# TensorE makes the first-layer dot products of groups two and three; those of group four move into the first step

### Which function is being tuned?

```python
h = jnp.maximum(_layernorm(x, axis=-1), 0.0)
for l in range(3):                                   # on h, called x here
    si = x @ attn_w[l, :d]; sj = x @ attn_w[l, d:]
    scores = si[:, :, None] + sj[:, None, :] + attn_b[l]
    scores = jnp.where(scores >= 0, scores, 0.2 * scores)
    scores = jnp.where(mask, scores, -jnp.inf)       # mask: adjacency or diagonal
    attn = jax.nn.softmax(scores, axis=-1)
    agg = jnp.einsum('bij,bjd->bid', attn, x)
    h = layernorm(x + agg, g1[l], beta1[l])
    ff = jax.nn.gelu(h @ W1[l] + b1[l], approximate=False) @ W2[l] + b2[l]
    x = layernorm(h + ff, g2[l], beta2[l])
return x_in + x
```

### What does the change do?

In the prologue the dots of groups two and three are made on TensorE: `transpose_x` turns the group's features into PSUM (`F`), `copy_xT` on ScalarE copies them into `G`, `dots_pe` multiplies them with the two attention vectors (`aT`, a new small load), and `take_s` on VectorE copies the 8 results for each token. The fourth group's dots stay on VectorE, now in the first step, and its scores are built from PSUM by `scores` like those of the first three groups, no longer through DRAM. The orders of the loads, of the prologue and of the first step are laid out anew on every engine; `first_body` replaces VectorE's first step. `exps`, `copy_eT`, `features` and the load of the Gelu table move on ScalarE. From the second step on, ScalarE and TensorE each have one call a chunk earlier (`copy_eT`, `transpose_e`).

```diff
             load_aw(0, s_const)
             load_adj(0)
             sp.dma_start(ab[:, :], attn_b.partition_broadcast(P)).then_inc(s_ab, 16)
+            sp.dma_start(aT[:, :, :].rearrange("p a k -> p (a k)"), attn_w[0].rearrange("(c p) -> p c", p=P),
+                         allow_slow_non_contiguous=True).then_inc(s_at, 16)
             sp.dma_start(W1raw[:, :, :], W1[0].rearrange("(k p) f -> p k f", p=P)).then_inc(s_w1raw, 16)
-            sp.dma_start(W2raw[:, :, :], W2[0].rearrange("(c p) d -> p c d", p=P)).then_inc(s_w2raw, 16)
             load_x(2)
             load_adj(1)
+            sp.dma_start(W2raw[:, :, :], W2[0].rearrange("(c p) d -> p c d", p=P)).then_inc(s_w2raw, 16)
             for dst, src in ((g1c, g1), (be1c, beta1), (b1c, b1)):
                 sp.dma_start(dst[:, :, :], src.rearrange("l (k p) -> p l k", p=P),
                              allow_slow_non_contiguous=True).then_inc(s_const2, 16)
             load_x(3)
+            load_adj(2)
             load_rows(0, s_rows)
             load_aw(1, s_rows)
             load_rows(1, s_rows)
-            load_adj(2)
...
+
+            def copy_xT(n, rows_x, xT):
+
+                act.wait_ge(xt_psum, n)
+                after(act, s_psum, n - 1)
+                nc.scalar.copy(xT[:, :, :], rows_x[:, :, :]).then_inc(xt_copied, 1)
 
             def normalise1(n, rt=r):
 
...
             features(0)
             features(1)
             w1_hi_part(0, 0, KH)
+            copy_xT(1, F[:, 0, :, :], G)
             exps(0)
             copy_eT(0)
             w2_hi_part(0, 0, KH)
             exps(1)
+            features(2)
             copy_eT(1, U)
-            nc.scalar.activation(warm[:, :], epsc[:, :], ACT.Gelu)
             normalise1(0, xin)
+            copy_xT(2, F[:, 0, :, :], G)
             act.wait_ge(s_const2, 16 * CONSTS2)
             for k in range(KD):
                 act.wait_ge(ht_psum, k + 1)
@@ -521,19 +536,32 @@
                     act.wait_ge(ht_first, 1)
                 nc.scalar.activation(Hhi[0][:, k, :], F[:, 1, k, :], ACT.Identity, bias=be1c[:, 0, k:k + 1],
                                      scale=g1c[:, 0, k:k + 1]).then_inc(h_act, 2)
-            features(2)
+            nc.scalar.activation(warm[:, :], epsc[:, :], ACT.Gelu)
+            features(3)
 
             def body(l, i, p):
                 n, nxt, far, last = at(l, i, 0), at(l, i, 1), at(l, i, 2), at(l, i, 3)
                 for c in range(KH):
                     gelu(n, l, c)
                     start = l == 0 and isinstance(i, int) and i == 0
-                    if c == 1 and start:
-                        features(3)
+                    if start:
+                        if c == 2:
+                            normalise1(nxt)
+                        if c == 3:
+                            affine_h(nxt, 0, 1)
+                        if c == 4:
+                            exps(far)
+                        if c == 5:
+                            copy_eT(far)
+                        if c == 6:
+                            features(4)
+                        if c == KH - 1:
+                            exps(last)
+                        continue
                     if c == 1:
                         if last_of_layer(l, i):
                             w1_hi_part(l + 1, 0, 2)
-                        if first_of_layer(l, i) and not start:
...
                             op1=ALU.mult, accum_out=sij[:, g, a * GPI + q:a * GPI + q + 1]).then_inc(dots_done, 1)
 
 
+            def take_s(n, rows_s):
+
+                dve.wait_ge(s_psum, n)
+                nc.vector.tensor_scalar(sij[:, n, :].rearrange("p (a q) -> p a q", a=2),
+                                        rows_s.rearrange("p (q a) -> p a q", a=2), 1.0, None,
+                                        ALU.mult).then_inc(dots_done, 2 * GPI)
+
             def statistics0(n):
                 if isinstance(n, int) and n < HEAD:
...
             mask(0)
             big_mask(0)
             scores(0, T)
-            dots(1, 1, 0)
-            copy_s(1, 1, 1, 0)
             mask(1)
             big_mask(1)
+            take_s(1, F[:, 1, 1, 0:2 * GPI])
+            copy_s(1, 1, 1, 0)
+            statistics0(2)
+            dve.wait_ge(in_bn, GPI * 3)
+            aggregate0(2)
+            scores(1, U)
+            minus_mean(2)
             reciprocal(0)
-            scores(1, U)
             residual(0, 0, xin)
             statistics1(0, xin)
             dve.wait_ge(bn1, GPI)
             aggregate1(0)
-            w1_lo(0, 0, 2)
-            statistics0(2)
-            w1_lo(0, 2, 4)
-            dve.wait_ge(in_bn, GPI * 3)
-            aggregate0(2)
+            w1_lo(0, 0, 4)
             w1_lo(0, 4, KH)
-            mask(2)
-            big_mask(2)
-            minus_mean(2)
-            dve.wait_ge(s_const2, 16 * CONSTS2)
-            first_h()
             statistics0(3)
             dve.wait_ge(in_bn, GPI * 4)
             dve.wait_ge(in_nmr, 3)
             aggregate0(3)
-            reciprocal(1)
-            residual(1, 1)
-            dve.wait_ge(mv1_done, GPI)
-            statistics1(1)
-            dve.wait_ge(bn1, GPI * 2)
-            dve.wait_ge(rs1_steps, 2)
-            aggregate1(1)
-            w2_lo(0, 0, 2)
-            dots(2, 2, 0)
+            mask(2)
+            big_mask(2)
+            dve.wait_ge(s_const2, 16 * CONSTS2)
+            first_h()
+            take_s(2, U[:, 1, 0:2 * GPI])
             copy_s(2, 2, 0, 0)
             minus_mean(3)
-            mask(3)
+            w2_lo(0, 0, 2)
+            reciprocal(1)
+
+            def first_body(rows_s):
+
+                residual(1, 1)
+                dve.wait_ge(mv1_done, GPI)
+                statistics1(1)
+                dve.wait_ge(bn1, GPI * 2)
+                dve.wait_ge(rs1_steps, 2)
+                aggregate1(1)
+                split_g(0, 1)
+                w2_lo(0, 2, 4)
+                scores(2, rows_s)
+                split_g(0, 2)
+                dots(3, 3, 0)
+                copy_s(3, 3, 1, 0)
+                mask(3)
+                split_g(0, 3)
+                statistics0(4)
+                dve.wait_ge(in_bn, GPI * 5)
+                dve.wait_ge(in_nmr, 4)
+                aggregate0(4)
+                w2_lo(0, 4, KH)
+                big_mask(3)
+                dve.wait_ge(s_rows, 16 * ROWS)
+                add_rows(0)
+                add_rows(1)
+                split_g(0, 4)
+                dve.wait_ge(cb_ready, 2)
+                h_rows(0, 0, 0, xin)
+                minus_mean(4)
+                reciprocal(2)
+                scores(3, rows_s)
+                split_g(0, 5)
+                mask(4)
+                split_g(0, 6)
+                h_rows(1, 1, 0)
 
             def body(l, i, p):
                 n, nxt, far, last, prev = at(l, i, 0), at(l, i, 1), at(l, i, 2), at(l, i, 3), at(l, i, -1)
                 new = input_group(l, i, 4)
-                start = l == 0 and isinstance(i, int) and i == 0
+                if l == 0 and isinstance(i, int) and i == 0:
+                    first_body(F[:, 1, :, :])
+                    return
                 for c in range(KH):
                     if c == 3 and prev is not None:
                         dve.wait_ge(bn2, GPI * (prev + 1))
...
             def keep_busy(count):
 
                 for at_ in range(count):
-                    nc.tensor.transpose(F[:, 0, 0, (at_ % GPI) * P:(at_ % GPI + 1) * P], ident[:, :], ident[:, :])
+                    nc.tensor.transpose(F[:, 1, 0, (at_ % GPI) * P:(at_ % GPI + 1) * P], ident[:, :], ident[:, :])
+
+            def transpose_x(n, rows_x):
+                pe.wait_ge(x0_done, GPI * (n + 1))
+                for k in range(KD):
+                    for q in range(GPI):
+                        last = nc.tensor.transpose(rows_x[:, k, q * P:(q + 1) * P], xs[:, n, q, k * P:(k + 1) * P], ident[:, :])
+                last.then_inc(xt_psum, 1)
+
+            def dots_pe(n, rows_s, xT):
+
+                pe.wait_ge(s_at, 16)
+                pe.wait_ge(xt_copied, n)
+                for q in range(GPI):
+                    for k in range(KD):
+                        last = nc.tensor.matmul(rows_s[:, 2 * q:2 * q + 2],
+                                                xT[:, k, q * P:(q + 1) * P], aT[:, :, k],
+                                                start=(q == 0 and k == 0), stop=(q == GPI - 1 and k == KD - 1))
+                last.then_inc(s_psum, 1)
 
             sj_rows(0, T)
-            keep_busy(24)
+            transpose_x(1, F[:, 0, :, :])
+            keep_busy(16)
+            dots_pe(1, F[:, 1, 1, 0:2 * GPI], G)
+            sj_rows(1, U)
+            keep_busy(8)
             transpose_e(0)
-            sj_rows(1, U)
             pe.wait_ge(t_ready, GPI)
             aggregate(0, 0)
             keep_busy(16)
             transpose_e(1, U)
+            transpose_x(2, F[:, 0, :, :])
             pe.wait_ge(r_done, GPI)
             aggregate(1, 1)
```

(61 more changed lines are left out.)

### Where does the old version spend its time?

How to read it: one execution, slowest core, us unless ns; L and a number is a source line. 1 busy time by engine, 2 the same in 40 slices (tenths; PEclk the granted TensorE clock), 3 DMA queues, 4 the chain that set the end, 5 groups by cost and what they waited for, 6 DMA issues and landing times.

```text
span 1273.4 us, 26883 instructions
## 1 busy us (share of the span) xinstructions
PE 1235.3 (97%) x7940; PEld 1117.2 (88%) x7940; DVE 1153.7 (91%) x2988; ACT 1061.3 (83%) x1938; POOL 573.9 (45%) x536
## 2 busy tenths in 40 slices
PE   4789999999999999999999999999999999999997
PEld 3678898888899989999999999998999999999996
DVE  7899999999999899989998999899989998998766
ACT  5689899898988898888888888888888888888853
POOL 1334445444544444445344434443555555455543
PEclk9899999999999999999999999999999999999999
DMA  7112111111200004000000000000111121112112
GB/s 205 60 42 59 35 34 41 58 33 33 92 9 9 10 18 121 9 8 17 8 8 8 17 8 9 15 12 10 43 49 42 43 72 50 41 55 61 42 34 83
DMA packets 58187, 51.05 MB, mean 40 GB/s; under 512 B 13456, under 2 KB 51216, under 8 KB 58128
## 3 DMA queue, kind: packets, MB, share of 16 engines
q1 hardware_dynamic: 44880, 38.17, 10.0%
q10 hardware_dynamic: 13248, 12.16, 3.5%
HBM read 41.83 MB, written 8.48 MB: 40 GB/s over the span
## 4 chain that ended last, share of the span: by engine, by line
PE 73%; DVE 11%; issue 9%; POOL 3%; ACT 2%; DVEq 1%; DMA 0%; ACTq 0%; POOLq 0%
PE F L1038 32%; PE U L1013 32%; PE T L988 5%; PE T L997 3%; DVE junk L594 1%; DVE Glo L710 1%; PE T L981 1%; DVE st L606 1%; DVE xs L757 1%; POOL Hlo L372 1%; POOL rs L354 1%; DVE xs L749 1%; DVE st L699 1%; POOL Glo L377 1%; DVE r L692 1%
## 5 line engine op out<-in xcount | busy, mean ns | idle before, releaser
L1038 PE MATMUL F<-W2hi,Ghi 128*128 128x256 f32 x1536 | 443.6, 289 | 5.8 <-DVE Glo L710 5.8
L1038 PE MATMUL F<-W2lo,Ghi 128*128 128x256 f32 x1536 | 429.5, 280 | 0.0
L1038 PE MATMUL F<-W2hi,Glo 128*128 128x256 f32 x1536 | 429.1, 279 | 0.0
L501 ACT ACTIVATE G<-U,b1c 128x512 f32<-128x512 f32 x384 | 264.5, 689 | 156.3 <-PE U L1013 152.5
L377 POOL TENSOR_TENSOR Glo<-G,Ghi 128x512 fp32r<-128x512 f32 x96 | 134.9, 1405 | 417.6 <-ACT Ghi L503 417.6
L1038 PEld LDWEIGHTS F<-W2hi,Ghi 128*128 128x128 f32 x1536 | 290.3, 189 | 22.3 <-issue 8.7
L1038 PEld LDWEIGHTS F<-W2lo,Ghi 128*128 128x128 f32 x1536 | 290.4, 189 | 12.9
L1038 PEld LDWEIGHTS F<-W2hi,Glo 128*128 128x128 f32 x1536 | 290.1, 189 | 0.0
L710 DVE TENSOR_TENSOR Glo<-G,Ghi 128x512 fp32r<-128x512 f32 x288 | 199.4, 693 | 85.1 <-ACT Ghi L503 84.8
L503 ACT ACTIVATE Ghi<-U,b1c 128x512 fp32r<-128x512 f32 x384 | 263.6, 686 | 0.0
L1013 PE MATMUL U<-Hhi,W1hi 128*128 128x512 f32 x768 | 244.7, 400 | 2.6 <-ACT Hhi L522 2.6
(11 more groups left out here) (86 smaller groups left out, 1811.0 us busy)
## 6 DMA issues: line engine op xcount, KB each, us to landing
t<-sj_dram ACTq DMA_DIRECT2D x45, 256.0 KB, 3.2
xs<-in_x_dram SPq DMA_DIRECT2D x16, 512.0 KB, 4.3
xin<-in_x_dram SPq DMA_DIRECT2D x15, 512.0 KB, 3.8
out_dram<-xs SPq DMA_DIRECT2D x15, 512.0 KB, 4.6
adjin<-in_adj_dram SPq DMA_DIRECT2D x16, 256.0 KB, 2.8
W1raw<-in_L_gnn_W_dram SPq DMA_DIRECT2D x3, 1024.0 KB, 9.6
W2raw<-in_L_gnn_W_dram SPq DMA_DIRECT2D x3, 1024.0 KB, 12.0
rows<-in_L_gnn_attn_w_dram SPq DMA_DIRECT2D x3, 256.0 KB, 6.5
```

What stands on the lines that cost most here:

```text
L501: nc.scalar.activation(G[:, c % 2, :], U[:, c % 2, :], ACT.Gelu, bias=b1c[:, l, c:c + 1]).then_inc(gelu_done, 1)
L1038: last = nc.tensor.matmul(F[:, p, b, d0:d0 + D], g[:, toks], w[:, c, :], start=(c == 0 and q % PER == 0 and at_ == 0), stop=(c == KH - 1 a ...
```

### How long did it take before?

| | before |
| --- | --- |
| time, median of 3 | 1275.88 us |
| profiled execution, its own time | 1275.52 us |
| its span | 1273.4 us |
| TensorE busy | 1235.3 us (97%) |
| VectorE busy | 1153.7 us (91%) |
| ScalarE busy | 1061.3 us (83%) |
| GpSimd busy | 573.9 us (45%) |
| chain that ended last | PE 73%, DVE 11%, issue 9% |
| mean granted TensorE clock | 0.991 |

### Faster or slower?

New time over old: 1.0071, so slower.

The changed kernel takes 1285.92 us, median of 5 (1282.51 to 1286.13), against 1275.97 us of the kernel before (1274.69 to 1277.02): slower by 10 us, ratio 1.0071 (1.0056 to 1.0086). The profiled execution took 1286.02 us, with a span of 1283.9 us.

The account below looks back on a forecast made before the run. The prediction took TensorE to bound the kernel from the second step on and VectorE to set the first step's end; 3.9 + 2.1 = 6.0 us saved gave 1275.9 - 6.0 = 1269.9 us, range 1267.0 to 1273.5 us.

Parts of the forecast that it names:

- The step that failed: From the second step on: TensorE bounds the kernel, busy all 25.00 us between 100 and 125 us; no changed pace stated.
- Its sum: From first step to kernel end: between 4 and 8 us of the gain survives, likeliest 3.9 + 2.1 = 6.0 us.
- The chance of 0.05 for slower: Whole kernel: chance 0.05 of being slower by over 0.2%, against 0.84 for faster and 0.11 for within 0.2%.
- The slower case that it named: First step: ScalarE's group-four features and Gelu load (1.3 us) precede Gelu, seventh Gelu waits, VectorE never catches up: 1279 us.
- That VectorE sets the first step's end: First step: VectorE sets the end, TensorE waiting 3.92 us for a Glo at 68.30 us before the second step's W1.
- taking dot products off it: VectorE, before the second step: two blocks of dot products fewer, 5.8 us; net 5.8 - 0.4 - 0.7 = 4.7 us less.
- The first W1: TensorE, first step: W1 starts at about 38.4 us in place of 37.25 us, as ScalarE copies twice more, about 1.1 us each.
- The residual of the third group: VectorE, first step: the third group's residual comes at 70 us in place of 73.88 us.
- the second step's W1: TensorE, start of the second step: W1 at 68 us, 8 us sooner than 75.81 us.
- The wait for TensorE's dot products: VectorE, prologue: waits about 1 us for the second group's dots, which TensorE issues behind 16 filler transposes.

### Why was the prediction wrong?

**Main cause.** The prediction was 1269.9 us, 6 us faster; the kernel took 1285.9 us, 10 us slower. The change declares a new tensor of 16 bytes a partition behind the weights (W1hi to W2lo) and ahead of the activations (Hhi, Hlo, Ghi, Glo); in the built program the weights start where they did and the activations 32 bytes higher (Hhi at byte 187872 in place of 187840). With the tensor in that place, TensorE's matmuls of W1 and W2 run slower in every step: by the start times in the traces (mean over 300 to 1100 us) the next matmul starts 234.0 ns after one of W1 (Hhi, W1lo) in place of 229.9, and 118.2 ns after one of W2 (W2hi, Glo) in place of 115.6. The changed kernel with that tensor declared last, and not one instruction different, took 1270.27 us, 15.7 us less. The kernel before with an unused tensor in the same place took 1289.0 us, 13.1 us more. And with the weights moved by the same 32 bytes as the activations it took 1275.41 us, ratio 0.9997 (0.9988 to 1.0007) to the kernel before.

**The step that failed** is one that the prediction did not even state: that from the second step on, where TensorE is busy all the time, a step takes as long as before, so that what the prologue wins is kept. Its sum (4 to 8 us survive, 6.0 likeliest) carried the gain of the first step to the end and put a change of pace in all later steps at nothing, without a reason. A step took 25.60 us in place of 25.26 us in the last layer, and 0.29 us more on the mean of 44 steps, 12.8 us in all. I had read the declarations in the diff and given them no price. The chance of 0.05 for slower rested on that.

**The slower case that it named** did not happen. It was that ScalarE's Gelu load and features of the fourth group, ahead of the first Gelu, hold the first step back and VectorE never catches up. The second step's W1 started at 72.26 us in the changed kernel, 3.5 us sooner than before.

**That VectorE sets the first step's end, and that taking dot products off it is worth something: right.** With the new tensor declared last the kernel gained 5.6 us (ratio 0.9956, 0.994 to 0.9973), where 6.0 us were predicted. The sizes inside were less good. The first W1 was put at 38.4 us, for two more copies on ScalarE, and came at 40.52 us (39.75 us with the new tensor last): TensorE made the third group's dot products just ahead of it, from 37.77 us on, 2.89 us long, which the prediction had priced at nothing, and ScalarE's last Hhi for it was ready only at 39.69 us. The residual of the third group was put at 70 us, the second step's W1 at 68 us. In the changed kernel VectorE's timeline reads (start, busy, and in brackets the idle time before and what ended it):

```profile
20.51 0.17 DVE L628 TENSOR_SCALAR sij<-F 128x8 f32<-128x8 f32 x1 [1.87 <-PE F L1114]
...
26.71 0.88 DVE L725 SCALAR_TENSOR_TENSOR xin<-T,rden,xs 128x256 f32<-128x256 f32 x2 [0.85 <-PE T L1040]
28.34 0.88 DVE L725 SCALAR_TENSOR_TENSOR xin<-T,rden,xs 128x256 f32<-128x256 f32 x2 [0.75 <-PE T L1040]
...
61.11 2.31 DVE L754 TENSOR_TENSOR hres<-xin,rows 128x1024 f32<-128x1024 f32 x1
63.45 2.20 DVE L756 TENSOR_TENSOR hres<-hres,rows 128x1024 f32<-128x1024 f32 x1
...
70.53 1.22 DVE L754 TENSOR_TENSOR hres<-r,rows 128x1024 f32<-128x1024 f32 x1
71.79 2.19 DVE L756 TENSOR_TENSOR hres<-hres,rows 128x1024 f32<-128x1024 f32 x1
74.19 1.66 DVE L725 SCALAR_TENSOR_TENSOR r<-T,rden,xs 128x256 f32<-128x256 f32 x4 [0.21 <-DVE hres L756]
```

The wait for TensorE's dot products was 1.87 us, where about 1 us was predicted. The first residual now waits twice for the aggregation, 1.6 us that I had not counted, because its transpose stands later on TensorE. And three passes over 1024 elements took 2.2 to 2.3 us where the same passes took 1.22 to 1.23 us in the kernel before, 3 us in all. GpSimd's timeline over the same stretch says why, and behind it stand both engines in the kernel before:

```profile
60.76 3.81 POOL L379 TENSOR_TENSOR Hlo<-hT,Hhi 128x512 fp32r<-128x512 f32 x2
70.85 2.04 POOL L384 TENSOR_TENSOR Glo<-G,Ghi 128x512 fp32r<-128x512 f32 x1 [6.28 <-ACT Ghi L516]
```

```profile
58.83 3.06 POOL L372 TENSOR_TENSOR Hlo<-hT,Hhi 128x512 fp32r<-128x512 f32 x2
62.54 1.23 DVE L721 TENSOR_TENSOR hres<-xin,rows 128x1024 f32<-128x1024 f32 x1
63.80 1.22 DVE L723 TENSOR_TENSOR hres<-hres,rows 128x1024 f32<-128x1024 f32 x1
...
66.19 1.23 DVE L723 TENSOR_TENSOR hres<-hres,rows 128x1024 f32<-128x1024 f32 x1
```

The new order puts these passes of VectorE on top of GpSimd's subtractions. VectorE's pass of 70.53 us, begun first, kept its 1.22 us; GpSimd's subtraction that began in it at 70.85 us took 2.04 us, where its next one, at 76.90 us, took 1.30 us; and VectorE's next pass, begun at 71.79 us while the subtraction ran, took 2.19 us. That these two kinds of pass take turns is my reading of the times; no run was made for it. So the third group's residual began at 74.19 us, no sooner than before (73.88 us). With the new tensor declared last it began at 72.67 us, and at 72.77 us in a run with the new tensor in its first place and only the aggregation's transpose and copy put back a chunk. So those 1.5 us are not the address. They go with TensorE's granted clock, which differs from execution to execution: 0.76 from 41 to 50 us in the changed kernel's profile, 0.89 and 0.90 in the other two. The same holds just ahead of the second step. This is TensorE's clock (the last column but two) from 70 to 73 us, in the changed kernel, in the kernel before, and with the new tensor last:

```profile
70.00:73.00 3.00, 3.00 (x15) 2.88 (x15) 2.97 (x4) 2.97 (x6) 2.04 (x1) 0.56 0.39 98
```

```profile
70.00:73.00 3.00, 3.00 (x10) 2.45 (x10) 2.97 (x6) 1.52 (x4) 0.00 (x0) 0.57 0.86 206
```

```profile
70.00:73.00 3.00, 3.00 (x21) 2.71 (x20) 2.75 (x3) 2.97 (x10) 1.38 (x1) 1.00 0.83 247
```

In the first two the granted clock was 0.56 and 0.57 over that stretch, in the third 1.00. The last W2 before the second step took 2.70 us in the changed kernel (69.56 to 72.26) and 1.46 us with the new tensor last (68.04 to 69.50), though TensorE had waited about as long before it (2.98 and 2.92 us).

That the time still came out as forecast with the new tensor last is partly luck: TensorE began its second step at 69.50 us, 6.3 us ahead of the kernel before, of which I estimate 1.5 us to be the clock (in the kernel before one chunk's W1 took 2.48 us from 70.22 us on, an earlier one 1.41 us, and W2 ahead of it 0.4 us more than its usual 1.5 us). It had 4.9 us of the lead left at the second step's aggregation (93.05 against 97.97 us), after short waits for VectorE and ScalarE, and 4.2 us at the last one (1209.40 against 1213.61 us).

**Other causes tried.** The aggregation's transpose and copy, which the change moves a chunk earlier in every step, are not it: put back, they leave the step at 25.61 us and the time at 1283.2 us. The phase of the engines after the new prologue is not it either, since the kernel before with the unused tensor, its prologue unchanged, shows the slow step (25.58 us).

**What is shown, and what only argued.** Shown is that the distance between what is declared after ident (the activations among it) and what is declared from W1hi to ident (the weights among it) decides: moved together nothing is lost, moved apart by 32, 64 or 128 bytes 13.1, 13.8 and 9.8 us are. Shown too, by the same start times, is that for the two kinds of the table the pace goes by the place of the kind's own operand. With Ghi and Glo alone moved by 32 bytes, W2's matmul (W2hi, Glo) goes from 115.6 to 118.6 ns and W1's (Hhi, W1lo) stays at 230.3 ns against 229.9; with Hhi and Hlo at 32 bytes and Ghi and Glo at 64, W1's takes 233.9 ns and W2's 120.0 ns, the same as with everything at 32 (234.2 ns) and everything at 64 (120.2 ns). The aggregation takes the same 1.89 us for its eight in both kernels late in the run. That it is TensorE's own reading of a matmul's two operands is only argued, from the slow pace being there with VectorE, with ScalarE or with GpSimd idle, each by itself (after Hhi, W1lo 234.2, 234.1 and 234.0 ns in the changed kernel). Not excluded is that the weights' own address counts as well, since no run moved the weights alone; by that account the 32 bytes would have to win for the weights exactly what they lose for the activations, in both kinds of matmul. By which rule a distance is good or bad is open. The two rules that I tried, starts at multiples of 64 bytes and a period of 128 bytes, were both wrong.

### What carries over to other kernels?

In these kernels a new tensor moved every tensor declared after it, and an unused one of 16 bytes cost 13.1 us of 1275.9. In a kernel that is bound by TensorE, declare additions last, compare the step time in the steady part of two traces before explaining anything in the part that was edited, and if a step differs with TensorE fully busy and its clock at 1.00, try the kernel before with the same padding: it needs no other edit and answers in one run. Compare the granted clock of the same stretch too, before a lead of some us in one profiled execution is put down to an edit. And the placement that the kernel before had by chance was worth 1% here (ratio 1.0102 with the unused tensor): whoever tunes such a kernel can try a few distances between weights and activations on purpose.

### What did the runs show of the hardware that was not expected?

Matmuls of the same instructions differ by over 1% in pace with the distance in SBUF between the operands: 25.26 us a step at the distances of the kernel before, 25.58 us with 32 bytes more, 25.62 us with 64, 25.55 us with 128, 25.51 us with Ghi and Glo alone moved by 32. The records don't show it as idle time: TensorE counts as busy for 100.00 of 100 us either way, with 643 matmuls in place of 650. None of VectorE, ScalarE and GpSimd is needed by itself for the loss (234.2, 234.1 and 234.0 ns after Hhi, W1lo with each idle, 229.9 ns in the kernel before). How soon the next matmul starts goes by the distance between the operands: from W2hi, Glo to the next 115.6 ns, against 118.6 ns with Ghi and Glo alone moved by 32 bytes. What in the chip does it, no run shows.

VectorE's passes over 1024 elements went from 1.22 us to between 2.19 and 2.31 us when they began while a GpSimd subtraction ran, 3 us in all for three of them, so an order of work that brings the two together has this to set against what it saves.
